# Cross-attention with adaptive LayerNorm: the softmax weights turned by transposing DMAs instead of TensorE

### What is the reference?

```python
xq  = ada_ln(x_q, t_vec, Wss_q, bss_q)        # layernorm, then scale and shift per batch
xkv = ada_ln(x_kv, t_vec, Wss_kv, bss_kv)
q = (xq @ Wq + bq).reshape(B, Lq, nh, dh)
kv = (xkv @ Wkv + bkv).reshape(B, Lkv, 2, nh, dh)
k, v = kv[:, :, 0], kv[:, :, 1]
scores = einsum('bqhd,bkhd->bhqk', q, k) / sqrt(dh)
attn = softmax(scores, axis=-1)
out = einsum('bhqk,bkhd->bqhd', attn, v).reshape(B, Lq, H)
return x_q + (out @ Wp + bp)
```

### What does the change do?

After normalising, the weights are written to the PSUM tile that TensorE's transposes used (still unturned). ScalarE casts them to a high fp16 part, VectorE subtracts to get the low part, both in `p16`, and SyncE issues one transposing DMA for each part, 128 x 1024 fp16 to `pt`. TensorE's `turn_p` is gone; `weigh` of unit i-3 now stands right behind the scores of unit i, where `weigh` of unit i-2 stood at the end of the step. VectorE's maximum, shift, normalising and split are each one instruction of 128 x 1024 instead of two of 128 x 512. The lists of SyncE, GpSimd, ScalarE and VectorE are put in another order.

```diff
 # SyncE
+            def turn_p(b, off, part):
+                if part == 0:
+                    wait(sp, pv_mm, unit(b, off))
+                    wait(sp, p_hi_done, upto(b, off))
+                else:
+                    wait(sp, p_split, upto(b, off))
+                sp.dma_start_transpose(out=pt[:, part, :, :], in_=p16[:, part, :, :].rearrange("p h l -> p (h l)"))\
+                  .then_inc(pT_landed[part], 16)
             def step(b, i):
+                turn_p(b, i - 2, 0)
+                turn_p(b, i - 2, 1)
+                load_xr(b, i - 1)
                 store(b, i - 4)
                 load_x(b, i + 12)
-                load_xr(b, i - 1)
...
 # GpSimd
             def step(b, i):
+                residual(b, i - 4)
                 await_rows(b, i + 9)
-                residual(b, i - 4)
+                half_sums(b, i - 1)
                 moments(b, i + 9)
                 await_moments(b, i + 9)
-                half_sums(b, i - 1)
-                normalise(b, i + 9)
-                add_rows(b, i - 4)
                 if 3 <= i <= 6:
                     scaled_wq_lo(b + 1, i - 3)
                 if 2 <= i <= 5:
                     scaled_wq(b + 1, i - 2)
+                add_rows(b, i - 4)
+                normalise(b, i + 9)
...
 # ScalarE
-            def turned_p(b, off, h):
-                wait(act, p_turned, 2 * unit(b, off) + h + 1)
-                if h == 0:
-                    wait(act, pv_mm, unit(b, off))
-                act.copy(pt_hi[:, 4 * h:4 * h + 4, :], ps_t[:, h, :].rearrange("p (g n) -> p g n", g=4))\
-                   .then_inc(pt_hi_done, 1)
+            def split_p(b, off):
+                wait(act, norm_done, upto(b, off))
+                wait(act, pT_landed[0], 16 * unit(b, off))
+                act.copy(p16[:, 0, :, :], weights).then_inc(p_hi_done, 1)
             def step(b, i):
+                split_p(b, i - 2)
+                turned_o(b, i - 3)
                 output(b, i - 4)
-                turned_o(b, i - 3)
-                turned_p(b, i - 2, 0)
-                turned_p(b, i - 2, 1)
...
 # VectorE
-                for h in range(2):
-                    hs = slice(HALF * h, HALF * (h + 1))
-                    dve.scalar_tensor_tensor(out=pr[:, off % 2, hs, :], in0=pr[:, off % 2, hs, :], scalar=P_UNIT,
-                                             in1=rden[:, hs].unsqueeze(2).to_broadcast([P, HALF, LKV]),
-                                             op0=ALU.mult, op1=ALU.mult).then_inc(norm_done, 1)
+                wait(dve, p_split, unit(b, off))
+                dve.scalar_tensor_tensor(out=weights, in0=pr[:, off % 2, :, :], scalar=P_UNIT,
+                                         in1=rden[:, :].unsqueeze(2).to_broadcast([P, NH, LKV]),
+                                         op0=ALU.mult, op1=ALU.mult).then_inc(norm_done, 1)
...
+            def split_p(b, off):
+                wait(dve, p_hi_done, upto(b, off))
+                wait(dve, pT_landed[1], 16 * unit(b, off))
+                dve.tensor_tensor(p16[:, 1, :, :], weights, p16[:, 0, :, :], ALU.subtract).then_inc(p_split, 1)
...
             def step(b, i):
-                score_max(b, i, 0)
-                score_max(b, i, 1)
+                score_max(b, i)
+                split_p(b, i - 2)
                 turned_o(b, i - 3)
+                softmax_shift(b, i)
                 weight_sums(b, i - 1)
-                turned_p(b, i - 2, 0)
-                turned_p(b, i - 2, 1)
+                turned_x(b, i + 8)
                 denominators(b, i - 1)
-                softmax_shift(b, i, 0)
-                softmax_shift(b, i, 1)
-                turned_x(b, i + 8)
                 query(b, i + 4)
                 normalise_p(b, i - 1)
...
 # TensorE
-            def turn_p(b, off):
-                for h in range(2):
-                    wait(pe, norm_done, 2 * unit(b, off) + h + 1)
-                    wait(pe, pt_done, 2 * unit(b, off - 1) + h + 1)
-                    for g in range(4):
-                        pair = 4 * h + g
-                        last = pe.transpose(ps_t[:, h, P * g:P * (g + 1)],
-                                            pr[:, off % 2, 2 * pair:2 * pair + 2, :].rearrange("p h l -> p (h l)"),
-                                            ident[:, :])
-                    last.then_inc(p_turned, 1)
...
-                wait(pe, pt_done, 2 * upto(b, off))
+                wait(pe, pT_landed[0], 16 * upto(b, off))
+                wait(pe, pT_landed[1], 16 * upto(b, off))
             def step(b, i):
                 score(b, i)
-                turn_p(b, i - 2)
+                weigh(b, i - 3)
                 project(b, i + 4)
                 turn_x(b, i + 8)
                 project_out(b, i - 3)
-                weigh(b, i - 2)
```

More of the change, by code:

```diff
@@ L59, in adaln_cross_attention @@
         first_banks = (ps_q, ps_o)
+        weights = ps_t.rearrange("p e (h l) -> p (e h) l", l=LKV)
+        scores = ps_s.rearrange("p e (h l) -> p (e h) l", l=LKV)
         rden = ps_v[:, 1, 0:NH]
@@ L107, in adaln_cross_attention @@
         v16 = sb("v16", [P, 2, 4, 2, HALF * DH], F16)
-        pt_hi = sb("pt_hi", [P, PAIRS, P], F16)
-        pt_lo = sb("pt_lo", [P, PAIRS, P], F16)
+        pt = sb("pt", [P, 2, PAIRS, P], F16)
         mx = sb("mx", [P, NH], F32)
@@ L154, in adaln_cross_attention @@
         q_lo = sb("q_lo", [P, 2, KC, 512], F16)
-        ctx_hi = sb("ctx_hi", [P, 2, KC, 512], F32R)
         with ExitStack() as scratch:
+            ctx_hi = sb("ctx_hi", [P, 2, KC, 512], F32R, scratch)
             ctx_lo = sb("ctx_lo", [P, 2, KC, 512], F32R, scratch)
+        p16 = sb("p16", [P, 2, NH, LKV], F16)
+        ctx_kept = sb("ctx_kept", [P, 2 * H], F32)
+        ctx_kept1 = sb("ctx_kept1", [P, KC, 512], F32)
         pr = sb("pr", [P, 2, NH, LKV], F32)
@@ L210, in adaln_cross_attention @@
             sem(n) for n in ("row_stats", "ln_step", "xh_ready", "xT_turned", "xT_hi_done", "xT_done"))
+        pT_landed = [sem(f"pT_landed{a}") for a in range(2)]
         sc_staged, w_tmp_done, w_hi_done, w_done = (
@@ L215, in adaln_cross_attention @@
         kb_done, vb_done = (sem(n) for n in ("kb_done", "vb_done"))
-        s_mm, mx_done, sub_done, exp_done, p_turned, pt_hi_done, pt_done = (
-            sem(n) for n in ("s_mm", "mx_done", "sub_done", "exp_done", "p_turned", "pt_hi_done", "pt_done"))
+        s_mm, mx_done, sub_done, exp_done, p_hi_done, p_split = (
+            sem(n) for n in ("s_mm", "mx_done", "sub_done", "exp_done", "p_hi_done", "p_split"))
         half_done, den_done, rden_done, norm_done, pv_mm, oT_hi_done, oT_done = (
@@ L344, in store @@
                 sp.dma_start(out_units[unit(b, off)], xr[:, off % 4, :]).then_inc(stored[off % 4], 16)
+            def turn_p(b, off, part):
+                if not exists(b, off):
+                    return
+                if part == 0:
[5 more added lines that the diff above has]
+                  .then_inc(pT_landed[part], 16)
             def step(b, i):
+                turn_p(b, i - 2, 0)
+                turn_p(b, i - 2, 1)
+                load_xr(b, i - 1)
                 store(b, i - 4)
                 load_x(b, i + 12)
-                load_xr(b, i - 1)
             for f in range(4):
@@ L372, in _ @@
             place_values(7)
+            turn_p(0, 0, 0)
+            turn_p(0, 0, 1)
             sp.wait_ge(wp_ready, 2)
@@ L378, in _ @@
                 step(0, i)
[L379 to L382, removed]
+            for b in range(1, B):
                 for i in range(PER):
@@ L649, in query_bias @@
                 wait(act, bq_staged, b + 1)
-            def turned_p(b, off, h):
+            def split_p(b, off):
                 if not exists(b, off):
                     return
-                wait(act, p_turned, 2 * unit(b, off) + h + 1)
-                if h == 0:
-                    wait(act, pv_mm, unit(b, off))
-                act.copy(pt_hi[:, 4 * h:4 * h + 4, :], ps_t[:, h, :].rearrange("p (g n) -> p g n", g=4))\
-                   .then_inc(pt_hi_done, 1)
+                if isinstance(b, int) and unit(b, off) == 0:
+                    act.wait_ge(v_mm, KC)
+                    act.wait_ge(k_mm, KC)
+                wait(act, norm_done, upto(b, off))
+                wait(act, pT_landed[0], 16 * unit(b, off))
+                act.copy(p16[:, 0, :, :], weights).then_inc(p_hi_done, 1)
             def query(b, off, bank=ps_q):
@@ L691, in exponential @@
                         act.wait_ge(qp_step, EXP_SCALED)
-                    wait(act, sub_done, 2 * upto(b, off))
+                    wait(act, sub_done, upto(b, off))
                     act.activation(pr[:, off % 2], pr[:, off % 2], ACT.Exp, scale=exp_scale[:, 0:1])\
@@ L703, in step @@
             def step(b, i):
+                split_p(b, i - 2)
+                turned_o(b, i - 3)
                 output(b, i - 4)
-                turned_o(b, i - 3)
-                turned_p(b, i - 2, 0)
-                turned_p(b, i - 2, 1)
```

(81 more changed lines are left out.)

### What did one profiled run look like?

The page is one execution under the profiler, slowest core; times in us unless marked ns, Lnnn a source line. Parts: engine busy times, 40 slices in busy tenths (PEclk is TensorE's granted clock), DMA queues, the critical chain, the costliest instruction groups (busy, mean ns, idle before and its releaser), DMA issues.

```text
span 1162.0 us, 32839 instructions
## 1 busy us (share of the span) xinstructions
PE 1139.4 (98%) x11115; PEld 706.2 (61%) x11115; DVE 1013.8 (87%) x1800; ACT 840.0 (72%) x1586; POOL 831.7 (72%) x933
## 2 busy tenths in 40 slices
PE   7989999999999999999999999999999999999997
PEld 4857656666666656565666666565656666666653
DVE  6666898989989898989899898989898989999895
ACT  3365677777777877777777877777777778777653
POOL 2263677778686877778686877878687777869545
PEclk8889999999999999999999999999999999999999
DMA  9131332323232222323232323223232323232222
GB/s 338 71 91 52 96 109 84 110 81 108 85 105 90 99 95 95 107 83 108 81 108 81 108 86 104 92 98 100 90 107 82 108 81 108 83 108 74 65 74 83
DMA packets 66065, 114.12 MB, mean 98 GB/s; under 512 B 6972, under 2 KB 13144, under 8 KB 66024
## 3 DMA queue, kind: packets, MB, share of 16 engines
q1 hardware_dynamic: 66000, 113.58, 29.3%
q10 hardware_dynamic: 24, 0.01, 0.0%
HBM read 77.90 MB, written 33.55 MB: 96 GB/s over the span
## 4 chain that ended last, share of the span: by engine, by line
PE 94%; issue 2%; POOL 1%; DVE 1%; DMA 1%; SPq 0%; POOLq 0%; ACT 0%; DVEq 0%
PE ps_q L1424 28%; PE ps_o L1494 27%; PE ps_t L1461 11%; PE ps_s L1445 8%; PE ps_v L1478 8%; PE ps_v L1407 5%; PE ps_o L1291 1%; PE ps_t L1375 1%; PE ps_t L1349 1%; PE ps_s L1349 1%; POOL xr L486 1%; PE ps_v L1375 1%; DMA cx<-in_ctx_dram 1%; PE ps_s L1375 0%; PE ps_v L1349 0%
## 5 line engine op out<-in xcount | busy, mean ns | idle before, releaser
L462 POOL TENSOR_TENSOR xr<-xr,bp_row 128x512 f32<-128x512 f32 x128 | 163.2, 1275 | 160.4 <-ACT junk L684 160.4
L1054 DVE TENSOR_REDUCE mx<-ps_s 128x8 f32<-128x512 f32 x256 | 164.9, 686 | 92.1 <-PE ps_s L1445 91.8
L493 POOL TENSOR_TENSOR half_den<-pr 128x512 f32<-128x512 f32 x128 | 164.0, 1281 | 72.0 <-ACT pr L693 48.0
L657 ACT CAST pt_hi<-ps_t 128x512 f16<-128x512 f32 x256 | 137.5, 589 | 90.8 <-PE ps_t L1461 90.8
L669 ACT ACTIVATE q_hi<-ps_q,cur_bq 128x512 f16<-128x512 f32 x126 | 86.6, 687 | 135.7 <-PE ps_q L1424 113.0
L486 POOL TENSOR_TENSOR xr<-y,xr 128x512 f32<-128x512 f32 x128 | 162.8, 1272 | 6.5 <-ACT y L629 6.5
L1074 DVE TENSOR_TENSOR pt_lo<-ps_t,pt_hi 128x512 f16<-128x512 f32 x256 | 163.4, 680 | 0.0
L1046 DVE SCALAR_TENSOR_TENSOR pr<-pr,ps_v 128x512 f32<-128x512 f32 x256 | 163.0, 677 | 0.0
L1066 DVE TENSOR_TENSOR pr<-ps_s,mx 128x512 f32<-128x512 f32 x256 | 162.2, 674 | 0.7 <-PE ps_t L1461 0.7
L693 ACT ACTIVATE pr<-pr,exp_scale 128x1024 f32<-128x1024 f32 x128 | 146.3, 1143 | 17.9 <-DVE pr L1066 17.9
L1461 PE MATMUL ps_t<-ident,pr 128*128 128x128 f32 x1024 | 140.0, 280 | 0.2 <-DVE pr L1046 0.2
(11 more groups left out here) (212 smaller groups left out, 2274.4 us busy)
## 6 DMA issues: line engine op xcount, KB each, us to landing
x_in<-in_x_dram SPq DMA_DIRECT2D x128, 256.0 KB, 2.8
xr<-in_x_dram SPq DMA_DIRECT2D x128, 256.0 KB, 2.9
out_dram<-xr SPq DMA_DIRECT2D x128, 256.0 KB, 2.0
raw<-in_L_xcond_Wss_kv_dram SPq DMA_DIRECT2D x4, 512.0 KB, 5.4
cx<-in_ctx_dram SPq DMA_DIRECT2D x4, 512.0 KB, 8.6
wss_q_raw<-in_L_xcond_Wss_q_dram SPq DMA_DIRECT2D x4, 512.0 KB, 9.7
raw<-in_L_xcond_Wkv_dram SPq DMA_DIRECT2D x2, 1024.0 KB, 11.1
v_all<-v SPq DMA_DIRECT2D x32, 64.0 KB, 2.2
```

The lines of the kernel that those rows point to most:

```text
L462: pool.tensor_tensor(xr[:, s, :], xr[:, s, :], bp_row[:, :], ALU.add).then_inc(xr_ready, 1)
L493: pool.tensor_tensor(half_den[:, :, :], pr[:, off % 2, :, 0:LKV // 2], pr[:, off % 2, :, LKV // 2:LKV], ALU.add).then_inc(half_done, 1)
L1054: dve.tensor_reduce(mx[:, HALF * h:HALF * (h + 1)], ps_s[:, h, :].rearrange("p (h l) -> p h l", l=LKV), AX_X, ALU.max)\
```

### What were the times without the change?

| | us |
|---|---|
| median of 3 runs | 1159.94 (1159.33 to 1160.41) |
| profiled execution, its own time | 1163.81 |
| its span in the profile | 1162.0 |
| busy: TensorE | 1139.4 (98%) |
| busy: VectorE | 1013.8 (87%) |
| busy: ScalarE | 840.0 (72%) |
| busy: GpSimd | 831.7 (72%) |
| DMA, mean rate | 98 GB/s |

### What was predicted before the run?

TensorE (7.19 us) and VectorE (7.2 us) were taken as level bounds; with 0.15 us for a hand-over, 7.35 us a step. 109 + 128 x 7.35 = 1050 us, with uneven steps 1055, range 1028 to 1250.

### Faster or slower?

Run time went down by 6.6%.

| | before | after |
|---|---|---|
| median of 4 runs, us | 1160.08 | 1080.70 (1080.05 to 1089.12) |
| ratio, 95% interval | | 0.9336 (0.9296 to 0.9375) |
| profiled execution, own time / span, us | 1163.81 / 1162.0 | 1089.12 / 1087.3 |
| one batch (8 steps), us | 65.66 | 60.17 |
| a plain step, us | 8.21 | 7.29 |

A forecast was written before the change was run, and what follows sets the result against it.

The forecast's parts named there:

- TensorE loses 1.02 us a step: TensorE's steady step: without turning the weights, 8.21 us would fall by 1.02 us to 7.19 us.
- VectorE would be level with TensorE, so merging matters: VectorE's step: 7.47 us of work, less about 0.07 us for each of four merged pairs, would be 7.2 us.
- 0.15 us a step for the split's wait on ScalarE's cast, 7.35 us in all: New hand-over: VectorE's split waits for ScalarE's cast after normalising; 0.15 us added, making a step 7.35 us.
- ScalarE has room: ScalarE, named with GpSimd, was said to have room; no time was added for it.
- The first and last steps keep their 109 us: Time outside 128 steps of 8.21 us: the remaining 109 us of 1160 was to be kept.
- uneven steps: A little added to the total for uneven steps, taking 1050 us to 1055 us.
- The rival, a slow transposing DMA, with break-even at 2.9 us each: DMA queue: 4.4 us per 256 KB transpose would need 11.2 us a step, 1543 us total; slower given 0.33.
- The product comes a step later to give the landing time: Product with the values: coming a step later, it leaves the second transpose nearly 5 us to land.

### Why was the prediction right, and where its terms were off?

Forecast were 1055 us, with a range of 1028 to 1250 us; measured were 1080.7 us, faster by 79 us where 105 us were forecast. The mechanism was right, TensorE's relief until VectorE is level with it; what ScalarE's new order would cost and why the product had to move were wrong.

The main cause of the gain is TensorE's relief. Eight idle transposes put back on TensorE in each step, all else of the change kept, took the kernel to 1199.8 us, 40 us above the kernel before: the gain is gone and what the change costs elsewhere stays. In a plain step TensorE was without a pause before (8.21 us), and is so after the change (7.29 us). Merging VectorE's instructions in the old kernel gave 1162.4 us, nothing. The sum closes: 0.92 us of relief in 128 steps is 118 us, ScalarE's new order takes back 1.85 us in each of 16 batches, 30 us, and the first and last steps 9 us; 79 us are left.

Point by point:

- *TensorE loses 1.02 us a step.* Right in kind, 0.1 us too much. By starts in the timeline a plain step lost 8.21 - 7.29 = 0.92 us, and the eight transposes stood 0.93 us before the next block. The 1.02 us was read from the chain of waits, which charges a block from end to end, and the transposes' end overlaps the next block's start by 0.16 us, that of the scores only by 0.07.
- *VectorE would be level with TensorE, so merging matters.* Right. VectorE's maxima are 7.29 us apart too. A merge saves 0.065 us (VectorE's pause grew by 0.26 us for four, forecast 0.07 each). With the halves back the step was 7.47 us and the kernel took 1094.1 us. Merging is therefore worth 13 of the 79 us, though only once the transposes are off TensorE.
- *0.15 us a step for the split's wait on ScalarE's cast, 7.35 us in all.* The wait is there, but smaller, and the step does not feel it. In the changed kernel the split starts 1.21 us after the maximum (603.92 to 605.13), 0.13 us after the cast's end, and in the old kernel with the instructions merged the next one starts 1.15 us after the maximum: 0.06 us of waiting, while TensorE sets the step with 7.29 us. With VectorE's halves back it was 0.13 us and counted, as VectorE then set the step. That the forecast of 7.35 came within 0.06 us of a plain step is partly luck: 0.10 us too little was left to TensorE, and 0.15 us were added for a wait that was not on the limiting engine.
- *ScalarE has room.* This step failed. In busy time it has (76%), but the change also moved the next batch's key blocks to the end of its list of step 7, right ahead of the scores that need them: TensorE waits 1.2 us there in each batch, and that step takes 1.26 us more than a plain one. The values, moved ahead of an exponential, make the next cast late; VectorE's split waits 0.64 us for it, and its step takes 0.58 us more. A batch takes 60.17 us where eight plain steps are 58.3. Spread over 8 steps that is 0.23 us, so the mean step is 7.52 and not 7.35: 0.17 x 128 = 22 us of the 26 us missed. With both at their old places the kernel took 1068.1 us and a batch 59.05, so 1.1 of the 1.85 us are shown to be their place; what remains is 0.7 us a batch.
- *The first and last steps keep their 109 us.* They take 1080.7 - 16 x 60.17 = 118 us, 9 us more. This takes the median time and the batch of the profiled execution; the profiled executions themselves have 126 us there against 113, 13 more. Of these, 7.7 us are TensorE waiting for `oT_lo` in the last units (14.5 us against 6.8), 3.4 us are the first landings and one of the last, and the clock has a part: after waits of 2.3 us TensorE's granted clock was 0.66 over 1040 to 1045 us, its lower level of 1.2 GHz for part of it, where the kernel before had 1.00 to its end. One output projection took 4.45 us there and the next 2.76. Against the 9 us stood 5 us that the forecast had added for uneven steps: 22 + 9 - 5 = 26.
- *The rival, a slow transposing DMA, with break-even at 2.9 us each.* It did not come about: one takes 1.41 us of the sixteen engines' time. With them left out of the steps the kernel took 1082.3 us, the same. The rival's price was taken from a landing time, and that is not what the queue is occupied for: a transpose lands 3.2 us after its issue, above the break-even, and still nothing waits for it in a plain step. The Trainium skill's page "DMA: Bandwidth & Descriptors" (Latency and other measured facts) gives a transposing DMA an effective 261 GB/s with a non-contiguous middle dimension and 350 to 400 GB/s when contiguous; 256 KB would be an estimated 1.0 us by the first and 0.7 by the second. The runs here give 1.41 us, 186 GB/s, slower than both, and plain transfers in the kernel before reach 334 GB/s (113.58 MB in 29.3% of 1162 us).
- *The product comes a step later to give the landing time.* The reason was wrong. With the product back at the end of the step the kernel took 1152.1 us, but TensorE hardly waited for landings (7.9 us in the run). It waited for VectorE to clear the PSUM bank that product and row turning share, 0.4 us in 116 steps, in a ring of 7.93 us through scores, maximum, split and VectorE's read of the product (`oT_lo`). The second transpose did land in time, in 3.2 us of nearly 5. But the move's worth is that it hides VectorE's read of the bank; the slack for the DMA is a by-product.

The two output projections in the last steps of the changed kernel, from its chain of waits (start, length, what):

```profile
1040.22 4.45 PE ps_o L1484 x12
...
1048.51 2.76 PE ps_o L1484 x12
```

The rule of the Trainium skill's page "VectorE: DVE Perf Modes" (Rules for kernel authors) is to turn a 128x128 block on TensorE where PSUM will do as destination. Per block that holds here, with 0.12 us on TensorE (0.93 us for eight) against 0.18 us of the DMA engines' time (1.41 us for eight), twice over for the two parts. The runs show when it does not pay: TensorE was the engine that set the step, and the DMA queue stood at 29%.

### What carries over to other kernels?

Work taken off an engine without a pause is worth its distance of starts, until the next engine's own list is as long. Reckon that second engine at once, since its small savings begin to count only then. In in-order lists a rare long entry is placed by who waits for it first, whatever the engine's busy share. And before moving a block "to give a transfer time", ask which shared buffer it also releases.

### What did the runs show of the hardware?

A transposing DMA from SBUF to SBUF of 128 x 1024 fp16 occupied SyncE's queue for 1.24 us to issue, against medians of 0.34 to 0.58 us for the plain 256 KB transfers of the same kernel, and landed after 3.0 to 5.1 us, 3.2 in the median. It added some 1,060 packets ((336402 - 68175) / 254), nearly all under 512 bytes. This traffic next to busy engines cost them next to nothing: without it the batch was 60.07 against 60.17 us.

Eight f32 transposes between fp16 blocks lengthened a plain step by 8.31 - 7.29 = 1.02 us behind the scores of the changed kernel, and by 0.92 us in the kernel before, where the projection followed them. Which neighbour makes the 0.1 us was not tried.
